# Product stage of a graph kernel in groups of two pairs: gathers sixteen in a row, the first product two pairs ahead, row factors in SBUF

## The chip, the cores and the metric

The kernel runs on one core of a Trainium2 chip. The metric is the device time of one execution in microseconds (us), median of three runs. TensorE is called PE here, VectorE DVE, ScalarE ACT, GpSimd POOL and SyncE SP.

## The reference, cut to what matters

Two graph layers follow one another: three graph convolutions with a residual and a layer norm, and then one layer that filters messages by distance and multiplies them over the edges of each target node. Only the second is touched:

```
bf  = exp(coeff * (dist[:, None] - centers) ** 2)       # 200000 edges x 128
bf  = ssp(bf @ W1 + b1)                                 # ssp(x) = softplus(x) - ln 2
bf  = ssp(bf @ W2 + b2)
msg = h[src] * edge_feat * bf                           # the cut-off factor also depends on dist
agg = segment_prod(msg, dst)                            # dst is sorted
out = ssp(agg @ W3 + b3)
x   = layernorm(x + out)
```

`h[src]` is a gather of 512-byte rows by the source node of each edge. The edges lie in such a way that partition p holds a run of 1564 consecutive ones, so the product over a segment is a chain of multiplications along the free axis of each partition.

## The kernel before

The program has four parts one after another: count tables, three graph convolutions, the product stage, and the output stage. The product stage lies between 2004.2 and 4399.7 us of the profiled execution.

The product stage works in 196 pairs (`PAIRS`) of blocks; a pair is 1024 columns, or 8 edges in each partition. The last pair has one block. For pair f:

- SP loads the distances (L1165), the edge features (L1178), and stores the running products (L1158), in one queue. The load of distances for pair f+4 waits for the first product of pair f.
- POOL issues 8 indirect DMAs (L1198), each of which gathers 128 rows of h into `hgat`, a ring of four pairs (`U`). Before pair f it waits until DVE has multiplied pair f-4 (`s_v`).
- ACT computes the squares (`square`, L1218) and the exponential (`gauss`, L1224), and around each of the two matrix products three further steps: from the first product `excess` and a rest (`rest1`, L1232 and L1234), `exp1` (L1241) and `log1` (L1247); from the second `rest2` (L1255), `exp2` (L1262) and `log2` (L1268). That makes nine instructions of 1024 columns for a pair.
- PE computes the first product `z1` (L1292), 4 matmuls in the trace, and the second `z2`, 34 matmuls in the trace (L1303 for the bias, L1307 for the rest). It takes them in the order z1(f+1), z2(f). `z1` goes into `ps1`, two PSUM banks, and so waits until `rest1` has read the pair before; `z2` goes into `ps2`, two buffers of two banks, and waits for `log1` of its pair and for DVE's product of the pair two before.
- DVE finishes the filter in place in PSUM (`larger`, L1344, and `times_ef`, L1352), multiplies by the gathered rows (`products`, L1361), and then carries the product along the edges (`run_on`): for each of 8 edges one TENSOR_SCALAR (L1379) that writes `factors`, in PSUM bank 6, and one TENSOR_TENSOR (L1382) that multiplies them by the edge's product and writes `rows_e`. Each of them reads what the one before wrote.

Every engine's order is written out by hand. ACT's order for step n is rest1(n), square(n+2), exp1(n), rest2(n-1), log1(n), exp2(n-1), gauss(n+2), log2(n-1), so that most instructions have one of another pair between them and the one whose result they read. DVE's order for pair f is larger(f+1), run_on(2f), times_ef(f+1), products(f+1), run_on(2f+1).

Of the kernel before, what the change touches and what calls it, by code (L numbers as in the profile page):

```python
# [12 lines left out]
ACT = mybir.ActivationFunctionType  # L13

P = 128
N = 6250
E = 200000
D = 128
# [3 lines left out]
C4 = 4  # L22
BLK = P * C4
# [32 lines left out]
PAIRS = -(-NB // 2)  # L56
PBLK = 2 * BLK
width = lambda f: BLK * min(2, NB - 2 * f)
# [7 lines left out]
def gnn(nc, x, src, dst, edge_attr, edge_weight, w1, b1, w2, b2, w3, b3, v1, c1, v2, c2, v3, c3, out):  # L66
# [14 lines left out]
    with outer:  # L81
# [22 lines left out]
        c1_over = sb("c1_over", [D, 1])  # L104
# [1004 lines left out]
        with ExitStack() as ph:  # L1109
            sbt = sb_in(ph)  # L1110
            U = 4
            Q = 4
# [13 lines left out]
            a2 = sbt("a24", [P, V, PBLK])  # L1126
            fa, fb, fixed = sbt("fa", [P, D]), sbt("fb", [P, D]), sbt("fixed", [P, D])
            fa_t, fb_t, ct = sbt("fa_t", [P, P]), sbt("fb_t", [P, P]), sbt("ct", [P, P + 1])
            ps1 = psum[:, 0:PBLK]
            ps2 = [psum[:, PBLK * (1 + r):PBLK * (2 + r)] for r in range(2)]  # L1130
            factors = banks[6].rearrange("p (c d) -> p c d", d=D)
            s_v, s_fac, s_row, s_run, s_link4 = (sem(n) for n in (
                "s_edge_products", "s_factor_ready", "s_row_ready", "s_block_run", "s_link4"))
            s_sq4, s_bas4, s_z14, s_r1, s_e14, s_l14, s_x14 = (sem(n) for n in (
# [16 lines left out]
            with nc.Block() as block:  # L1151
# [40 lines left out]
                @block.gpsimd  # L1192
                def _(pool):
                    for f in range(PAIRS):
                        if f >= U:
                            pool.wait_ge(s_v, f - U + 1)
                        for c in range(width(f) // P):
                            pool.indirect_dma_start(out=hgat[:, f % U, c, :], out_offset=None, in_=x1_d,  # L1198
                                                    in_offset=bass.IndirectOffsetOnAxis(
                                                        ap=edge_src[:, 2 * f + c // C4, c % C4:c % C4 + 1], axis=0)  # L1200
                                                    ).then_inc(s_gt[f % U], 16)
                    for r in range(U):
                        pool.wait_ge(s_rst[r], stored_in(r))
                    pool.indirect_dma_start(out=fixed[:], out_offset=None, in_=run_d,
                                            in_offset=bass.IndirectOffsetOnAxis(ap=e_row[:, 0:1], axis=0)
                                            ).then_inc(s_fg, 16)
                    pool.wait_ge(s_fx, 1)
                    pool.indirect_dma_start(out=run_d, out_offset=bass.IndirectOffsetOnAxis(ap=e_row[:, 0:1], axis=0),
                                            in_=fixed[:], in_offset=None).then_inc(s_fs, 16)
                    pool.wait_ge(s_fs, 16)  # L1210

                @block.scalar
                def _(act):
                    def square(f):
                        if f < PAIRS:
                            part = dist[:, f % Q, 0:width(f)]
                            act.wait_ge(s_di[f % Q], 16 * (f // Q + 1))
                            nc.scalar.activation(part, part, ACT.Square, bias=center[:]).then_inc(s_sq4, 1)  # L1218

                    def gauss(f):  # L1220
                        if f < PAIRS:
                            part = dist[:, f % Q, 0:width(f)]
                            act.wait_ge(s_sq4, f + 1)
                            nc.scalar.activation(part, part, ACT.Exp, scale=COEFF).then_inc(s_bas4, 1)  # L1224

                    def rest1(f):
                        if f < PAIRS:
                            n = width(f)
                            act.wait_ge(s_z14, f + 1)
                            if f >= R:  # L1230
                                act.wait_ge(s_z24, f - R + 1)
                            nc.scalar.activation(excess[:, f % R, 0:n], ps1[:, 0:n], ACT.Relu, bias=c1_over[:]  # L1232
                                                 ).then_inc(s_x14, 1)
                            nc.scalar.activation(a1[:, f % R, 0:n], ps1[:, 0:n], ACT.Relu, bias=c1_turned[:], scale=-1.0  # L1234
                                                 ).then_inc(s_r1, 1)

                    def exp1(f):
                        if f < PAIRS:
                            l = a1[:, f % R, 0:width(f)]
                            act.wait_ge(s_r1, f + 1)  # L1240
                            nc.scalar.activation(l, l, ACT.Exp, bias=soft_max[:], scale=-1.0).then_inc(s_e14, 1)  # L1241

                    def log1(f):
                        if f < PAIRS:
                            l = a1[:, f % R, 0:width(f)]
                            act.wait_ge(s_e14, f + 1)
                            nc.scalar.activation(l, l, ACT.Ln, bias=halves[:], scale=0.5).then_inc(s_l14, 1)  # L1247

                    def rest2(f):
                        if 0 <= f < PAIRS:  # L1250
                            n = width(f)
                            act.wait_ge(s_z24, f + 1)
                            if f >= V:
                                act.wait_ge(s_g4, f - V + 1)
                            nc.scalar.activation(a2[:, f % V, 0:n], ps2[f % 2][:, 0:n], ACT.Relu, bias=soft_max[:],  # L1255
                                                 scale=-1.0).then_inc(s_r2, 1)

                    def exp2(f):
                        if 0 <= f < PAIRS:
                            l = a2[:, f % V, 0:width(f)]  # L1260
                            act.wait_ge(s_r2, f + 1)
                            nc.scalar.activation(l, l, ACT.Exp, bias=soft_max[:], scale=-1.0).then_inc(s_e24, 1)  # L1262

                    def log2(f):
                        if 0 <= f < PAIRS:
                            l = a2[:, f % V, 0:width(f)]
                            act.wait_ge(s_e24, f + 1)
                            nc.scalar.activation(l, l, ACT.Ln, bias=halves[:], scale=0.5).then_inc(s_l24, 1)  # L1268

                    nc.scalar.preload_act_table_set("natural_log_exp_and_others")  # L1270
                    for f in range(2):
                        square(f)
                        gauss(f)
                    for n in range(PAIRS + 1):
                        rest1(n)
                        square(n + 2)
                        exp1(n)
                        rest2(n - 1)
                        log1(n)
                        exp2(n - 1)  # L1280
                        gauss(n + 2)
                        log2(n - 1)

                @block.tensor
                def _(pe):
                    def z1(f, n=PBLK):
                        pe.wait_ge(s_bas4, f.value(1, 1))
                        if f.reg is not None or f.const:
                            pe.wait_ge(s_x14, f.value())
                            pe.wait_ge(s_r1, f.value())  # L1290
                        for a in range(0, n, BLK):
                            last = nc.tensor.matmul(ps1[:, a:a + BLK], v1_sb[:], dist[:, f.ring(Q), a:a + BLK],  # L1292
                                                    start=True, stop=True)
                        last.then_inc(s_z14, 1)

# [14 lines left out]

                    TURNS = (PAIRS - 1 - Q) // Q
                    z1(At(0))
                    pe.wait_ge(s_one, 1)
                    for n in range(Q):
                        z1(At(n + 1))
                        z2(At(n))
                    with pe.Fori(0, TURNS) as it:
                        for h in range(Q):
                            z1(At(Q + h + 1, it, Q))
                            z2(At(Q + h, it, Q))  # L1320
                    for n in range(Q * (TURNS + 1), PAIRS):
                        if n + 1 < PAIRS:
                            z1(At(n + 1), width(n + 1))
                        z2(At(n), width(n))
                    pe.wait_ge(s_fab, 2)
                    nc.tensor.transpose(banks[6][:, 0:P], fa[:], ident[:])
# [5 lines left out]
                def _(dve):  # L1332
# [60 lines left out]
                    for p, part in ((0, c2_hi), (32, c2_mid), (64, c2_lo)):  # L1393
                        last = nc.vector.tensor_copy(c2_b[p:p + 1, :], part[p:p + 1, :])
                    last.then_inc(s_one, 1)
                    larger(0)
                    times_ef(0)
                    products(0)
                    for f in range(PAIRS):
                        larger(f + 1)  # L1400
                        run_on(2 * f)
                        times_ef(f + 1)
                        products(f + 1)
                        run_on(2 * f + 1)
                    last = rows_e[:, (PAIRS - 1) % U, width(PAIRS - 1) // P - 1, :]
                    dve.wait_ge(s_run, NB)
                    nc.vector.memset(ct[:, 0:1], 1.0).then_inc(s_ct, 1)
# [183 lines left out]
```

## Time and profile before

| | us |
|---|---|
| device time, median of 3 runs (4062.43 to 4064.96) | 4063.07 |
| span of the profiled execution, first to last instruction | 4526.7 |
| product stage within that span | 2395.5 |
| all else within that span | 2131.2 |

| engine | busy, us | share of the span |
|---|---|---|
| PE (matmul) | 3408.9 | 75% |
| DVE | 3296.3 | 73% |
| ACT | 2866.3 | 63% |
| POOL | 1926.4 | 43% |

No time for the profiled execution is recorded beside its span, and the span alone is 463.6 us longer than the median of the runs that were timed without the profiler. The two must therefore be kept apart in everything that follows.

A line of a group names the source line, the engine, the operation, what is written and read, and how often; then the busy time and the mean duration of one, and the idle time of the engine just before such instructions with what ended it. In a line of the timeline the first number is the start and the second the busy time, both in us, and the brackets hold the idle time before. "remote" stands for a releaser that the profile can't name, and "issue" for time in which the engine waited for nothing that it shows.

### The profile page before, as it was taken

The numbers are of one execution on the slowest core, as the hardware profiler recorded it, in microseconds if no ns is written. First come the engines' busy times: TensorE is split into PE (matmuls) and PEld (weight loads), VectorE is DVE, ScalarE is ACT, GpSimd is POOL, SyncE is SP. The second block draws the span as 40 slices with busy tenths as digits, with TensorE's granted clock in tenths as the row PEclk, the third lists the DMA queues.
The fourth block names the chain that finished last, engine by engine and source line by source line (L and its number), as shares of the span: only waits on it lengthen the run. The fifth ranks groups of instructions, "written<-read, shape, count | busy, mean of one in ns | idle before, by whom it ended". The sixth has DMA issues, their size and how long they took to land. (4 is left out here: it accounts for less than half of the span.)

```text
span 4526.7 us, 61194 instructions
## 1 busy us (share of the span) xinstructions
PE 3408.9 (75%) x21477; PEld 2773.7 (61%) x21477; DVE 3296.3 (73%) x5075; ACT 2866.3 (63%) x3090; POOL 1926.4 (43%) x1883
## 2 busy tenths in 40 slices
PE   5888889899999999965566666666666666666642
PEld 4777777688888888844445555555555555555542
DVE  9999999755555555545667777777777777777774
ACT  3666665544444454436667777777777777777753
POOL 6222000412102201135556666666666666666633
PEclk9888888899999999987777777877777777777775
DMA  4444333699999999964556666676666666666632
GB/s 139 130 131 132 128 127 128 242 308 305 304 302 307 305 301 313 319 194 134 141 157 182 175 179 178 176 182 176 180 177 176 181 177 180 175 178 179 174 112 59
DMA packets 363341, 876.56 MB, mean 194 GB/s; under 512 B 54730, under 2 KB 213695, under 8 KB 363175
## 3 DMA queue, kind: packets, MB, share of 16 engines
q1 hardware_dynamic: 272471, 739.80, 50.5%
q0 software_dynamic: 59936, 119.71, 13.4%
q10 hardware_dynamic: 30768, 15.26, 1.1%
q8 instruction: 54, 0.88, 0.1%
q14 instruction: 112, 0.92, 0.1%
HBM read 653.46 MB, written 221.09 MB: 193 GB/s over the span
## 5 line engine op out<-in xcount | busy, mean ns | idle before, releaser
L1198 POOL DMA_INDIRECT hgat<-x_rows,edge_src x1564 | 1475.6, 943 | 889.7 <-DVE prod_e L1361 451.9
L898 PE MATMUL psum<-wide,hp 128*128 128x490 f32 x4704 | 1096.2, 394 | 14.8 <-DVE wide L988 14.1
L898 PEld LDWEIGHTS psum<-wide,hp 128*128 128x128 f32 x4704 | 884.1, 189 | 208.0 <-issue 15.7
L821 ACT CAST wide<-gran 128x1470 fp32r<-128x1470 bf16 x336 | 478.1, 1423 | 582.1 <-PE psum L898 562.0
L1303 PE MATMUL psum<-c_b,one_b 96*128 96x512 bf16 x391 | 213.0, 545 | 794.7 <-ACT a L1247 742.0
L988 DVE CAST wide<-gran 128x1960 fp32r<-128x1960 bf16 x336 | 447.2, 1331 | 436.5 <-PE psum L898 403.5
L609 PEld LDWEIGHTS psum<-hi_hot,lo_hot 128*128 128x128 bf16 x7840 | 545.5, 155 | 215.7 <-issue 73.0
L1379 DVE TENSOR_SCALAR psum<-rows_e,edge_same,edge_first 128x128 f32<-128x128 f32 x1564 | 644.9, 412 | 42.5
L1307 PEld LDWEIGHTS psum<-v_sb,excess 128*128 128x128 f32 x3128 | 629.0, 280 | 36.5
L525 ACT CAST stage<-psum 128x490 bf16<-128x490 f32 x784 | 451.2, 576 | 306.4 <-PE psum L609 296.6
L609 PE MATMUL psum<-hi_hot,lo_hot 128*128 128x49 bf16 x7840 | 573.7, 219 | 91.7 <-DVE hi_hot L401 90.3
L1303 PEld LDWEIGHTS psum<-c_b,one_b 96*128 96x128 bf16 x391 | 46.8, 120 | 959.6 <-issue 476.8
L1344 DVE SCALAR_TENSOR_TENSOR psum<-psum,a 128x1024 f32<-128x1024 f32 x196 | 241.0, 1230 | 520.6 <-ACT a L1268 498.7
L1307 PE MATMUL psum<-v_sb,excess 128*128 128x128 f32 x3128 | 615.0, 363 | 0.0
L1307 PE MATMUL psum<-v_sb,a 128*128 128x128 f32 x3128 | 561.6, 339 | 9.6 <-issue 9.6
L1255 ACT ACTIVATE a<-psum,soft_max 128x1024 f32<-128x1024 f32 x196 | 217.7, 1111 | 553.7 <-remote 543.0
L794 POOL DMA_INDIRECT x_sb<-h_rows,last_i x147 | 174.1, 1184 | 898.5 <-DMA h_rows<-h_out 864.4
L398 DVE TENSOR_TENSOR lo_hot<-lo_t,rep_lo 128x8960 bf16<-128x8960 bf16 x112 | 539.6, 4818 | 4.8 <-ACT hi_t L505 4.5
L1307 PEld LDWEIGHTS psum<-v_sb,a 128*128 128x128 f32 x3128 | 533.6, 257 | 10.0 <-issue 10.0
L1382 DVE TENSOR_TENSOR rows_e<-psum,prod_e 128x128 f32<-128x128 f32 x1564 | 455.3, 291 | 53.4
L1292 PE MATMUL psum<-dist,v_sb 128*128 128x512 f32 x782 | 376.7, 603 | 41.7 <-ACT dist L1224 25.7
L560 PE MATMUL psum<-stage,ident_b 128*128 128x490 bf16 x791 | 344.0, 436 | 0.2 <-ACT stage L525 0.2
(218 smaller groups left out, 3655.5 us busy)
## 6 DMA issues: line engine op xcount, KB each, us to landing
gran<-step_counts SPq DMA_DIRECT2D x336, 857.5 KB
dist<-weight_by_step SPq DMA_DIRECT2D x195, 512.0 KB
running_products<-rows_e SPq DMA_DIRECT2D x195, 512.0 KB
step_counts<-stage SPq DMA_DIRECT2D x112, 857.5 KB
ef<-in_edge_attr SPq DMA_DIRECT2D x195, 448.0 KB
hgat<-x_rows,edge_src POOLq DMA_INDIRECT x1564
kn<-keep_and_norm_of_steps SPq DMA_DIRECT2D x48, 490.0 KB
ef<-in_edge_attr SPq DMA_DIRECT2D x171, 64.0 KB
```

The source lines that it names most:

```text
L398: nc.vector.tensor_tensor(lo_hot[:, r], lo_of.unsqueeze(2).to_broadcast([P, 7, P, GS]), rep_lo[:].unsqueeze(1).to_broadcast([P, 7, P, GS]) ...
L525: nc.scalar.copy(stage[:, u % 2, :, g * GS:(g + 1) * GS], banks[f % 4][:, 0:GS * NT].rearrange("p (s h) -> p h s", h=NT)).then_inc(s_ev, 1)
L560: return nc.tensor.matmul(counts, ident_b[:], stage[:, r, :, g * GS:(g + 1) * GS], start=False, stop=False)
L609: last = nc.tensor.matmul(banks[f % 4][:, s * NT:(s + 1) * NT], lo_hot[:, u % 2, g, :, s], hi_hot[:, u % 2, g * GS + s, 0:NT], start=True, ...
L821: nc.scalar.copy(wide[:, i % WIDE, :, NEARC:SB], gran[:, i % RING, :, NEARC:SB]).then_inc(s_wf, 1)
L898: last = nc.tensor.matmul(y, hps[:, 7 * g + t, part, :], wide[:, r, :, t * IS:(t + 1) * IS], start=first, stop=last_)
L988: nc.vector.tensor_copy(wide[:, i % WIDE, :, 0:NEARC], gran[:, i % RING, :, 0:NEARC]).then_inc(s_wn, 1)
L1198: pool.indirect_dma_start(out=hgat[:, f % U, c, :], out_offset=None, in_=x1_d, in_offset=bass.IndirectOffsetOnAxis(ap=edge_src[:, 2 * f + ...
L1292: last = nc.tensor.matmul(ps1[:, a:a + BLK], v1_sb[:], dist[:, f.ring(Q), a:a + BLK], start=True, stop=True)
L1307: last = nc.tensor.matmul(z[:, at:at + D], part[:, f.parity(), at:at + P], v2_sb[:], start=False, stop=part is a1 and c == C4 - 1)
L1379: nc.vector.tensor_scalar(factors[:, c], before, edge_same[:, b, c:c + 1], edge_first[:, b, c:c + 1], ALU.mult, ALU.add).then_inc(s_fac, 1)
L1382: nc.vector.tensor_tensor(rows_e[:, r, e, :], factors[:, c], prod_e[:, f % R, e, :], ALU.mult).then_inc(s_row if c < C4 - 1 else s_run, 1)
```

## The change

- `ps1` becomes two buffers of two banks (banks 0 to 3), `ps2` moves to banks 4 to 7, and `factors` moves from PSUM bank 6 to SBUF.
- PE takes z1 two pairs ahead: z1(f+2), z2(f).
- ACT's order becomes groups of two pairs: all of the second half of a pair, all of the first half of the pair two on, the same for the next pair, then two squares and two exponentials for the pairs six and seven on. `rest1` writes the rest before the excess.
- DVE's order becomes: larger, times_ef and products of a pair together, run_on(2f), the same for the next pair, then three run_on in a row.
- Before every second pair POOL also waits for `s_z24`, the second product of the pair before. It then issues 16 gathers.

```diff
-            ps1 = psum[:, 0:PBLK]
-            ps2 = [psum[:, PBLK * (1 + r):PBLK * (2 + r)] for r in range(2)]
-            factors = banks[6].rearrange("p (c d) -> p c d", d=D)
+            ps1 = [psum[:, PBLK * r:PBLK * (1 + r)] for r in range(2)]
+            ps2 = [psum[:, PBLK * (2 + r):PBLK * (3 + r)] for r in range(2)]
+            factors = sbt("factors", [P, C4, D])
...
                     for f in range(PAIRS):
+                        if f >= 2 and f % 2 == 0:
+                            pool.wait_ge(s_z24, f)
                         if f >= U:
                             pool.wait_ge(s_v, f - U + 1)
...
-                    for n in range(PAIRS + 1):
-                        rest1(n)
-                        square(n + 2)
-                        exp1(n)
-                        rest2(n - 1)
-                        log1(n)
-                        exp2(n - 1)
-                        gauss(n + 2)
-                        log2(n - 1)
+                    for a in range(0, PAIRS, 2):
+                        for f in (a, a + 1):
+                            second_half(f)        # rest2, exp2, log2
+                            first_half(f + 2)     # rest1, exp1, log1
+                        square(a + 6)
+                        square(a + 7)
+                        gauss(a + 6)
+                        gauss(a + 7)
...
                     z1(At(0))
+                    z1(At(1))
...
-                            z1(At(Q + h + 1, it, Q))
+                            z1(At(Q + h + 2, it, Q))
                             z2(At(Q + h, it, Q))
...
-                    for f in range(PAIRS):
-                        larger(f + 1)
+                    for f in range(0, PAIRS, 2):
+                        multiplied(f)             # larger, times_ef, products
                         run_on(2 * f)
-                        times_ef(f + 1)
-                        products(f + 1)
+                        multiplied(f + 1)
                         run_on(2 * f + 1)
+                        run_on(2 * f + 2)
+                        run_on(2 * f + 3)
```

## Rows read from the trace of the kernel before

**Rows 1.** Busy by stretch: PE, PEld, DVE, ACT, POOL; PEclk, DMA share, GB/s.

```profile
2004.20:2325.00 320.80, 172.03 (x806) 130.62 (x806) 175.13 (x365) 200.12 (x195) 173.76 (x184) 0.74 0.53 147
2325.00:4355.00 2030.00, 1362.92 (x6536) 1106.17 (x6536) 1556.48 (x3269) 1590.41 (x1548) 1298.07 (x1376) 0.79 0.67 177
4399.70:4526.70 127.00, 35.07 (x150) 29.01 (x150) 53.47 (x196) 40.63 (x79) 48.37 (x51) 0.54 0.20 57
```

**Rows 2.** Groups by line and shape, 3000 to 3500 us, steady part of the stage.

```profile
L1198 POOL DMA_INDIRECT hgat<-x_rows,edge_src x340 | 320.7, 943 | 179.7 <-issue 91.4 <-DVE prod_e L1361 88.3
L1379 DVE TENSOR_SCALAR psum<-rows_e,edge_same,edge_first 128x128 f32<-128x128 f32 x339 | 139.8, 412 | 9.2
L1382 DVE TENSOR_TENSOR rows_e<-psum,prod_e 128x128 f32<-128x128 f32 x338 | 98.4, 291 | 11.6
```

**Rows 3.** Timeline of one period; POOL's eight gathers run from 3010.16 to 3019.85.

```profile
3010.16 0.94 POOL L1198 DMA_INDIRECT hgat<-x_rows,edge_src  x1 [2.05 <-DVE prod_e L1361]
...
3018.50 1.88 PE L1292 MATMUL psum<-dist,v_sb 128*128 128x512 f32 x4
3018.91 0.94 POOL L1198 DMA_INDIRECT hgat<-x_rows,edge_src  x1 [0.31 <-issue]
...
3021.72 1.11 ACT L1255 ACTIVATE a<-psum,soft_max 128x1024 f32<-128x1024 f32 x1 [2.54 <-remote]
```

**Rows 4.** Timeline in the ragged start, after 24 gathers nearly in a row.

```profile
2179.48 1.01 PE L1292 MATMUL psum<-dist,v_sb 128*128 128x512 f32 x1 [1.09 <-issue]
2180.11 0.94 POOL L1198 DMA_INDIRECT hgat<-x_rows,edge_src  x1 [0.30 <-issue]
...
2181.61 1.01 PE L1292 MATMUL psum<-dist,v_sb 128*128 128x512 f32 x1 [1.11 <-issue]
2184.66 1.11 ACT L1255 ACTIVATE a<-psum,soft_max 128x1024 f32<-128x1024 f32 x1 [14.30 <-remote]
```

**Rows 5.** DVE's timeline in the stage's last microseconds, gathers done.

```profile
4365.47 1.22 DVE L1361 TENSOR_TENSOR prod_e<-hgat,psum 128x1024 f32<-128x1024 f32 x1
...
4373.69 1.22 DVE L1352 TENSOR_TENSOR psum<-psum,ef 128x1024 f32<-128x1024 f32 x1
4374.94 1.22 DVE L1361 TENSOR_TENSOR prod_e<-hgat,psum 128x1024 f32<-128x1024 f32 x1
4376.08 0.41 DVE L1379 TENSOR_SCALAR psum<-rows_e,edge_same,edge_first 128x128 f32<-128x128 f32 x1
```

**Rows 6.** The line of the products over the whole span, minimum, median, maximum in ns.

```profile
L1361 DVE TENSOR_TENSOR prod_e<-hgat,psum x196: 689/1222/1222, 2057.2 to 4392.8; 128x1024 f32<-128x1024 f32 x195, 128x512 f32<-128x512 f32 x1
```

**Rows 7.** ACT's timeline from one `rest2` to the next, in a stretch without idle time.

```profile
2193.80 1.10 ACT L1255 ACTIVATE a<-psum,soft_max 128x1024 f32<-128x1024 f32 x1
...
2195.84 1.14 ACT L1262 ACTIVATE a<-a,soft_max 128x1024 f32<-128x1024 f32 x1
2196.88 1.05 ACT L1224 ACTIVATE dist<-dist 128x1024 f32<-128x1024 f32 x1
...
2202.94 1.11 ACT L1255 ACTIVATE a<-psum,soft_max 128x1024 f32<-128x1024 f32 x1
```

**Rows 8.** ACT's timeline where `log1` stands right behind its own `exp1`.

```profile
2017.77 1.13 ACT L1241 ACTIVATE a<-a,soft_max 128x1024 f32<-128x1024 f32 x1
2018.94 1.15 ACT L1247 ACTIVATE a<-a,halves 128x1024 f32<-128x1024 f32 x1
```

**Rows 9.** DVE groups with all operands in SBUF, whole span.

```profile
L1409 DVE TENSOR_SCALAR fb<-rows_e,part_new,part_one 128x128 f32<-128x128 f32 x1 | 0.3, 343 | 0.0
L1539 DVE TENSOR_TENSOR x_sb<-x_sb,soft 128x128 f32<-128x128 f32 x1 | 0.3, 292 | 0.0
```

**Rows 10.** Gathers and a TENSOR_SCALAR of the convolutions: minimum, median, maximum in ns.

```profile
L794 POOL DMA_INDIRECT x_sb<-h_rows,last_i x147: 938/947/1757, 968.0 to 1994.2; - x147
L1040 DVE TENSOR_SCALAR x_sb<-x_sb,mom,rstd x49: 331/343/536, 1950.8 to 2000.2; 128x128 f32<-128x128 f32 x49
```

More of the change, by code:

```diff
@@ L1231, in rest1 @@
                                 act.wait_ge(s_z24, f - R + 1)
-                            nc.scalar.activation(excess[:, f % R, 0:n], ps1[:, 0:n], ACT.Relu, bias=c1_over[:]
+                            nc.scalar.activation(a1[:, f % R, 0:n], ps1[f % 2][:, 0:n], ACT.Relu, bias=c1_turned[:],
+                                                 scale=-1.0).then_inc(s_r1, 1)
+                            nc.scalar.activation(excess[:, f % R, 0:n], ps1[f % 2][:, 0:n], ACT.Relu, bias=c1_over[:]
                                                  ).then_inc(s_x14, 1)
-                            nc.scalar.activation(a1[:, f % R, 0:n], ps1[:, 0:n], ACT.Relu, bias=c1_turned[:], scale=-1.0
-                                                 ).then_inc(s_r1, 1)
                     def exp1(f):
@@ L1270, in _, with first_half, second_half @@
                     nc.scalar.preload_act_table_set("natural_log_exp_and_others")
+                    def first_half(f):
+                        rest1(f)
+                        exp1(f)
+                        log1(f)
+                    def second_half(f):
+                        rest2(f)
+                        exp2(f)
+                        log2(f)
                     for f in range(2):
@@ L1273, in _ @@
                         gauss(f)
-                    for n in range(PAIRS + 1):
-                        rest1(n)
-                        square(n + 2)
-                        exp1(n)
-                        rest2(n - 1)
-                        log1(n)
-                        exp2(n - 1)
-                        gauss(n + 2)
-                        log2(n - 1)
+                    for f in range(2):
+                        first_half(f)
+                        square(f + 2)
+                        gauss(f + 2)
+                    for f in range(4, 6):
+                        square(f)
+                        gauss(f)
+                    for a in range(0, PAIRS, 2):
[6 more added lines that the diff above has]
+                        gauss(a + 7)
                 @block.tensor
@@ L1287, in z1 @@
                         pe.wait_ge(s_bas4, f.value(1, 1))
-                        if f.reg is not None or f.const:
-                            pe.wait_ge(s_x14, f.value())
-                            pe.wait_ge(s_r1, f.value())
+                        if f.reg is not None or f.const >= 2:
+                            pe.wait_ge(s_r1, f.value(1, -1))
+                            pe.wait_ge(s_x14, f.value(1, -1))
                         for a in range(0, n, BLK):
-                            last = nc.tensor.matmul(ps1[:, a:a + BLK], v1_sb[:], dist[:, f.ring(Q), a:a + BLK],
+                            last = nc.tensor.matmul(ps1[f.parity()][:, a:a + BLK], v1_sb[:], dist[:, f.ring(Q), a:a + BLK],
                                                     start=True, stop=True)
@@ L1312, in _ @@
                     z1(At(0))
+                    z1(At(1))
                     pe.wait_ge(s_one, 1)
                     for n in range(Q):
-                        z1(At(n + 1))
+                        z1(At(n + 2))
                         z2(At(n))
@@ L1318, in _ @@
                         for h in range(Q):
-                            z1(At(Q + h + 1, it, Q))
+                            z1(At(Q + h + 2, it, Q))
                             z2(At(Q + h, it, Q))
                     for n in range(Q * (TURNS + 1), PAIRS):
-                        if n + 1 < PAIRS:
-                            z1(At(n + 1), width(n + 1))
+                        if n + 2 < PAIRS:
+                            z1(At(n + 2), width(n + 2))
                         z2(At(n), width(n))
@@ L1395, in _, with multiplied @@
                     last.then_inc(s_one, 1)
-                    larger(0)
-                    times_ef(0)
-                    products(0)
-                    for f in range(PAIRS):
-                        larger(f + 1)
+                    def multiplied(f):
+                        larger(f)
+                        times_ef(f)
+                        products(f)
+                    for f in range(0, PAIRS, 2):
+                        multiplied(f)
                         run_on(2 * f)
-                        times_ef(f + 1)
-                        products(f + 1)
+                        multiplied(f + 1)
                         run_on(2 * f + 1)
+                        run_on(2 * f + 2)
+                        run_on(2 * f + 3)
                     last = rows_e[:, (PAIRS - 1) % U, width(PAIRS - 1) // P - 1, :]
```

## The prediction

> **What bounds the kernel now.** I read the table first, because its two times don't agree: the profiled span is 4526.7 us and the runs without the profiler take 4063.07. The sum has to be made in the second, so the question is which of the recorded waits are in it.
>
> The stretches come next [rows 1]. In 2325 to 4355 POOL makes 1376 gathers, 8 a pair, so 172 pairs in 2030 us: 11.80 us a pair. In each such period PE is busy 7.9 us, DVE 9.05, ACT 9.25 and POOL 7.5: none is full, so a wait closes the circle. The timeline shows it [rows 3]. PE starts its last matmul group at 3018.50 with 1.88 us of work, yet ACT's rest2, which needs only the second product before that group, starts at 3021.72, behind a releaser that the profile can't name. POOL's last gather ended at 3019.85, 1.87 us earlier. In the ragged start POOL gathers 24 times nearly in a row; PE then takes one matmul every 2.13 us (2179.48 to 2181.61) instead of one every 0.47, and ACT waits 14.30 us for the product, until 3.6 us after the last gather [rows 4]. So while POOL gathers, PE's signals come late, and after some 38 matmuls (what PE issues in one period without stalling) PE itself crawls. With eight gathers POOL, starting 0.25 us after DVE's product, holds the signal for 8 x 1.25 + 1.8 us, which is the period.
>
> Is that in the timed runs? Outside the product stage the profile has 2131.2 us, in parts where PE or DVE is nearly full. That leaves 4063.1 - 2131.2 = 1931.9 for the stage. From its start to the first product are 53.0 us and from the last product to its end 6.9 [rows 6]; the other 195 periods take at most 1872 / 195 = 9.60 us, and 9.50 if 20 us of the median lie around the span. Where gathers are done, DVE runs from product to product in 9.47 us without a gap [rows 5]. So the timed kernel is within 0.13 us of DVE's own pace, and the holding is, as I argue it, a cost of recording PE's instructions. I take 9.55 us for the timed pair. The spacing of gathers (943 ns and 91.4/298 = 307 ns of issue, 1.25 us) [rows 2] would make 9.98 a pair, more than the 9.60 that there is room for, so an unrecorded gather costs at most 1.20.
>
> **The change part by part.** All per pair; 196 pairs.
>
> DVE. Eight TENSOR_SCALAR lose their PSUM output: 412 ns becomes 343, the one row with both operands in SBUF and two scalars per partition [rows 2, 9]. 8 x 0.069 = -0.55. The TENSOR_TENSOR stays: 291 against 292 with both inputs in SBUF. Larger and times_ef now stand next to each other, the second reading the first: such a neighbour starts after 1.25 us and a free one after 1.14 (4373.69 to 4374.94, 4374.94 to 4376.08) [rows 5], +0.11; and a pair has one overlap fewer between run_on and a long instruction, +0.1. DVE: 9.47 - 0.55 + 0.2 = 9.13.
>
> ACT. Its nine instructions take 9.14 us in the old order when nothing holds them (2193.80 to 2202.94), with 1.04 from start to start of exp2 and the free gauss behind it [rows 7]. Where log1 stands right behind its exp1 the distance is 1.17 [rows 8]. The old order has no such neighbours; the new one has three a pair: rest2 and exp2, exp2 and log2, exp1 and log1 (the swap inside rest1 spares the fourth, and the squares come in twos). 3 x 0.13 = +0.39, ACT 9.53. That is now the longest, so what DVE saves is given back here.
>
> Does the new order close a longer circle? Put the group's first rest2 at 0. l2 of its first pair is at 3.5, DVE's product at 7.2; log1 of the pair two on ends at 7.7, so PE's second product starts then. The second pair's rest2 starts at 7.5, its product ends at 14.8, its partner's log1 at 15.3, squares and exponentials at 19.1. PE has 7.9 us of work a pair at the recorded clock, so it ends the last second product near 21 to 23; it is wanted by rest2 at 19.1 + 7.5 = 26.6. POOL starts 16 gathers there and is done by 19 to 20 us later, some 10 us before the products that read them. Nothing in it exceeds ACT's 19.1 a group. z1 two ahead takes a wait off PE that is not late; I cost it at nothing. Its cover is those 3 to 5 us of slack of PE. The queue of SP stays in the same order: its loads of distances wait for a z1 that now comes a pair earlier, its stores for run_on calls that come up to 5 us later; both rings are four deep. Behind POOL's new wait stand only gathers, and behind them DVE's products.
>
> POOL. It was nearly as long as DVE before (up to 9.60), and DVE instructions that work in SBUF alone can get in its way: gathers of the convolutions, beside such instructions of 1.1 to 1.4 us, took up to 1757 ns against 938 [rows 10], and a TENSOR_SCALAR of the new kind up to 536 against 343. Before, every instruction of run_on had a PSUM operand, and the mean gather stayed at 943. Now 16 instructions of 0.3 us a pair have none. At least nothing; at most about half of one instruction, 0.17, in each gather. I take 0.03 for each of eight, nearer the low end because the gaps between such short instructions let POOL in: POOL at most 9.60 + 0.24 = 9.84.
>
> The Trainium skill ("SBUF — State Buffer", section "Who interferes with whom") says that VectorE and GpSimd share one port pair under an exclusive lock, taken by a tensor_scalar between SBUF operands in a two-port mode, and by two SBUF inputs against a GpSimd instruction that reads SBUF. By that rule all of run_on would contend, and by none of it before. The trace agrees as far as the stretched gathers above go; no row has gathers beside many short ones.
>
> So the pair takes between ACT's 9.53 and POOL's 9.84. I take 9.67, 0.12 more than 9.55: +24 us, **4087**. The same against the profile's own time would not hold: 16 gathers in a row hold PE's signals for 20 + 1.8 + 0.25 = 22.0 us a group if PE gets its two pairs done, 11.0 a pair; but PE crawls after 38 matmuls, and then its second pair's 7.9 us come behind, 15.0 a pair. The recorded span may be anything from 4400 to 5150 while the time hardly moves. The ends of the stage change by a few us: the first z1 and z2 are as before.
>
> **The rivals.**
>
> *Less waiting, faster* (B). The neighbours on ACT cost nothing unrecorded, and an unrecorded gather 1.14 or less; then ACT 9.14, DVE 9.13 and slack for each to be late in: 9.2. -0.35 x 196 = -69, 3994. For it: what the 9.55 holds beyond 9.47 is waiting, and DVE loses 0.34. Against: 1.17 against 1.04 is plain in the trace, in parts where nothing is late.
>
> *The holding is real* (C). Then the sixteen are worth it: 11.02 against 11.81, -0.79 x 196 = -155, 3908. Against: 1931.9 us have no room for it. If it is real and PE crawls too (D), 15.0: +3.2 x 196 = +625, 4688.
>
> *DVE and POOL block each other* (E), slower. Each gather waits 0.09, half of a half-overlapped instruction: 1.29 x 8 = 10.3, +0.75 x 196 = +147, 4210. It decides as soon as a gather costs more than ACT's 9.53 / 8 = 1.19, so almost at once. Against: the four-deep ring lets POOL be late, not slow. That is the rule above as a mechanism of this kernel.
>
> *The change doesn't do what it says*: the sixteen gathers are only in a row if POOL is still busy when the next wait is met; with 19.1 us a group and 19.2 to 20 of gathers it never stops, and the wait is empty. It costs the same as the forecast and is in it.
>
> **How the numbers follow.** Forecast 0.47 (its own range 4057 to 4125, from -0.03 and from +0.29 a pair), B 0.20, C 0.13, D 0.05, E 0.15. The range 3985 to 4215 takes in B and nearly all of E and leaves out C and D, about 0.2. Within 0.2% is 8.1 us to either side, about what a measurement of this kernel tells from no change. Faster: B, C and nothing of the forecast, 0.33. Within: the lower fourth of the forecast and a little of B, 0.14. Slower 0.53.
>
> **What would show it.** The TENSOR_SCALAR of run_on at 343 ns or near it: the step on DVE. Starts 1.17 apart at rest2, exp2, log2 and at exp1, log1, and ACT at 19.1 a group where it isn't held: the step on ACT. Mean gathers of 0.95 to 0.98 us and not over 1.03: the forecast and not E. rest2 starting about 2 us after the sixteenth gather in the profile, while the time stays above 4000: the holding is the recorder's. A time near 3908 makes that argument wrong, one near 3994 the cost of neighbours; PE stalls of 2 us in the trace with a time over 4400 would be D.

## The result, and the profile after

The changed kernel takes 4098.39 us (4 runs, 4093.72 to 4099.97) against 4064.02 for the kernel before (4 runs); the ratio is 1.0085, 95% interval 1.0073 to 1.0097. The forecast was 4087. The kernel before ran in 4060 to 4066 us in every later comparison as well.

The profile after shows what the prediction had to infer. This is its head and slice table, and then the groups of DVE and POOL between 2600 and 3600 us, which answer to [rows 2].

```profile
span 4096.5 us, 61336 instructions
PE 3229.8 (79%) x21477; PEld 2600.5 (63%) x21477; DVE 3265.5 (80%) x5075; ACT 2919.0 (71%) x3090; POOL 1960.6 (48%) x1883
...
ACT  3666666544444445444599999999999999999973
POOL 7122200061220121011377777777777777777774
```

```profile
L1200 POOL DMA_INDIRECT hgat<-x_rows,edge_src x792 | 760.4, 960 | 241.4 <-issue 240.8 <-DVE prod_e L1380 0.6
L1398 DVE TENSOR_SCALAR factors<-rows_e,edge_same,edge_first 128x128 f32<-128x128 f32 x791 | 294.2, 372 | 36.7
...
L1401 DVE TENSOR_TENSOR rows_e<-factors,prod_e 128x128 f32<-128x128 f32 x790 | 232.8, 295 | 27.1
...
L1380 DVE TENSOR_TENSOR prod_e<-hgat,psum 128x1024 f32<-128x1024 f32 x99 | 120.9, 1221 | 54.5 <-DMA hgat<-x_rows,edge_src 52.7
```

The span is 4096.5 us, 2 us from the time: recorded executions aren't slow as such. POOL shows only 76% busy between 2600 and 3600 us, but its idle time is all "issue", 304 ns before each gather, and 0.6 us of anything else in 1000. There it never waits: eight gathers are 8 x (0.960 + 0.304) = 10.11 us, the period. The mean gather is 960 ns where it was 943, and the TENSOR_SCALAR has come down from 412 to 372 ns, not to 343. The profile now names gathered rows as what DVE waits for before its products, 52.7 of 54.5 us.

The first and the last gather of the stage stand in one line: minimum, median and maximum in ns, first and last start in us. The timeline shows POOL's only long stall, and ACT with two neighbours that depend on each other.

```profile
L1200 POOL DMA_INDIRECT hgat<-x_rows,edge_src x1564: 940/944/1130, 2001.7 to 3989.3; - x196
```

```profile
2020.59 0.94 POOL L1200 DMA_INDIRECT hgat<-x_rows,edge_src  x1 [0.30 <-issue]
2032.58 0.94 POOL L1200 DMA_INDIRECT hgat<-x_rows,edge_src  x1 [11.05 <-PE psum L1325]
...
3017.86 1.15 ACT L1264 ACTIVATE a<-a,soft_max 128x1024 f32<-128x1024 f32 x1
3019.04 1.15 ACT L1270 ACTIVATE a<-a,halves 128x1024 f32<-128x1024 f32 x1
```

From 2001.7 to 3989.3 are 1563 steps; less the 10.7 us that the wait adds once (11.05 of idle less 0.30 of issue), one step is (1987.6 - 10.7) / 1563 = 1.2648 us. The median gather is 944 as before: some are stretched and most are not. The maximum of 1130 says nothing of this: it is the very first gather, and the kernel before has one like it (1129, below).

### The profile page after: what moved, and what is told of

Its sections match the earlier page's. It is cut to its first block and busy times, and to the rows that moved or that the text cites. A ratio compares the mean times of both kernels' runs of the same rounds, so it can differ in the third digit from the quotient of the medians.

```text
span 4096.5 us, 61336 instructions
## 1 busy us (share of the span) xinstructions
PE 3229.8 (79%) x21477; PEld 2600.5 (63%) x21477; DVE 3265.5 (80%) x5075; ACT 2919.0 (71%) x3090; POOL 1960.6 (48%) x1883
## 5 line engine op out<-in xcount | busy, mean ns | idle before, releaser
L1200 POOL DMA_INDIRECT hgat<-x_rows,edge_src x1564 | 1501.4, 960 | 496.3 <-issue 484.3
L1398 DVE TENSOR_SCALAR factors<-rows_e,edge_same,edge_first 128x128 f32<-128x128 f32 x1564 | 581.0, 372 | 73.3 <-DVE rows_e L1401 1.0
L1321 PE MATMUL psum<-c_b,one_b 96*128 96x512 bf16 x391 | 182.0, 465 | 510.1 <-DVE prod_e L1380 503.4
L1325 PEld LDWEIGHTS psum<-v_sb,excess 128*128 128x128 f32 x3128 | 517.6, 234 | 41.9 <-issue 16.3
L1325 PE MATMUL psum<-v_sb,excess 128*128 128x128 f32 x3128 | 510.2, 317 | 0.0
L1401 DVE TENSOR_TENSOR rows_e<-factors,prod_e 128x128 f32<-128x128 f32 x1564 | 460.9, 295 | 53.6
L1310 PE MATMUL psum<-dist,v_sb 128*128 128x512 f32 x782 | 396.1, 631 | 122.0 <-ACT excess L1236 92.5
L1325 PE MATMUL psum<-v_sb,a 128*128 128x128 f32 x3128 | 479.5, 304 | 0.0
L1325 PEld LDWEIGHTS psum<-v_sb,a 128*128 128x128 f32 x3128 | 450.7, 222 | 0.0
L1380 DVE TENSOR_TENSOR prod_e<-hgat,psum 128x1024 f32<-128x1024 f32 x196 | 238.8, 1218 | 99.2 <-DMA hgat<-x_rows,edge_src 95.3
L300 POOL DMA_INDIRECT rows<-packed_edges,chunk_i x62 | 163.7, 2641 | 282.6 <-DVE hi_b L427 249.3
```

The lines of the kernel that those rows point to most:

```text
L1310: last = nc.tensor.matmul(ps1[f.parity()][:, a:a + BLK], v1_sb[:], dist[:, f.ring(Q), a:a + BLK], start=True, stop=True)
L1325: last = nc.tensor.matmul(z[:, at:at + D], part[:, f.parity(), at:at + P], v2_sb[:], start=False, stop=part is a1 and c == C4 - 1)
L1398: nc.vector.tensor_scalar(factors[:, c], before, edge_same[:, b, c:c + 1], edge_first[:, b, c:c + 1], ALU.mult, ALU.add).then_inc(s_fac, 1)
L1401: nc.vector.tensor_tensor(rows_e[:, r, e, :], factors[:, c], prod_e[:, f % R, e, :], ALU.mult).then_inc(s_row if c < C4 - 1 else s_run, 1)
```

## The experiments

**What the kernel before does in an ordinary execution.** No edit: the same kernel, profiled again.

> The kernel before, unchanged, profiled once more. Theory R (recording the instructions holds PE's signals whenever POOL gathers): the profiled span is again near 4527 us while the time is 4064. Theory S (the execution that was profiled was an unusual one): the span is within 5 us of the time, 4059 to 4064, its product stage takes 9.5 to 9.9 us a pair and shows what closes that period: by my prediction DVE back to back at 9.47 with gathers spaced 1.20 or less, by the rival POOL never idle with gathers spaced 1.24 to 1.25.

Measured 4061.88 (10 runs), span 4060.3, ratio 0.9999 (0.9989 to 1.0008). Groups from 2600 to 3600 us, and the line of the gathers, over the whole span and from 2600 to 3600 us:

```profile
L1198 POOL DMA_INDIRECT hgat<-x_rows,edge_src x801 | 755.8, 944 | 244.2 <-issue 244.2
L1379 DVE TENSOR_SCALAR psum<-rows_e,edge_same,edge_first 128x128 f32<-128x128 f32 x800 | 329.7, 412 | 21.7
...
L1361 DVE TENSOR_TENSOR prod_e<-hgat,psum 128x1024 f32<-128x1024 f32 x100 | 122.2, 1222 | 54.5 <-issue 44.4 <-DVE psum L1352 7.6
```

```profile
L1198 POOL DMA_INDIRECT hgat<-x_rows,edge_src x1564: 940/944/1129, 2001.8 to 3953.3; - x196
...
L1198 POOL DMA_INDIRECT hgat<-x_rows,edge_src x801: 940/944/956, 2600.0 to 3598.8; - x161
```

Theory S, with the rival inside it: POOL is never idle but for issue. (3953.3 - 2001.8) / 1563 = 1.2486 us a gather, 9.99 a pair. The share of busy time points the other way: in these 1000 us ACT is busy for 922.8, DVE for 896.5 and POOL for only 755.8. DVE, in whose pace I had put the period, stands idle before its products for 54.5 us in 1000, as long as in the changed kernel, though here the profile calls most of it "issue". The profile on which the prediction rests is of an execution more than 460 us longer than any other of this kernel here, in which PE's signals were held; the same recorder gave spans of 4060.3 and 4096.5. So the holding is not a cost of recording. It was not met again, and what set it off stays open.

**One part of the change alone: the factors in SBUF.** The kernel before with

```diff
-            factors = banks[6].rearrange("p (c d) -> p c d", d=D)
+            factors = sbt("factors", [P, C4, D])
```

> The kernel before with one part of the change alone: the row factors in SBUF instead of PSUM bank 6. Theory P (POOL sets the period, and SBUF-only DVE instructions stretch its gathers from 943 to about 960 ns): slower by 1564 x 0.017 = 27 us, 4091. Theory D (DVE sets the period at 9.47, and 8 TENSOR_SCALAR lose 0.04 to 0.07 us each): faster by up to 0.3 to 0.55 us a pair as far as ACT's 9.14 lets it, 60 to 65 us, 4000.

Measured 4090.15, ratio 1.0072 (1.0055 to 1.0089): within 1 us of theory P's 4091. DVE's instructions are shorter and the kernel slower.

```profile
L1198 POOL DMA_INDIRECT hgat<-x_rows,edge_src x790 | 760.4, 962 | 240.8 <-issue 240.8
L1379 DVE TENSOR_SCALAR factors<-rows_e,edge_same,edge_first 128x128 f32<-128x128 f32 x788 | 282.7, 359 | 21.4
...
L1361 DVE TENSOR_TENSOR prod_e<-hgat,psum 128x1024 f32<-128x1024 f32 x99 | 120.9, 1221 | 101.2 <-issue 93.3 <-DVE psum L1352 4.9 <-DMA hgat<-x_rows,edge_src 1.2
```

What DVE gains it spends idle before the products: 101.2 us in 1000 where it had 54.5. The gathers are 18 ns longer each, which makes 28 us. No order, no wait and no buffer of the products is changed here, so the place of the factors alone does it.

**The wait left out.** The changed kernel with

```diff
-                        if f >= 2 and f % 2 == 0:
-                            pool.wait_ge(s_z24, f)
```

> The changed kernel without POOL's wait for the second product, so that gathers run up to four pairs ahead and not in groups. Theory P (POOL is never idle after its start, so the wait is empty): within 5 us of the changed kernel except for the 11 us at the start that the wait costs once, 4087 to 4099. A rival by which the grouping itself costs (transfers bunched, 52.7 us of waits for gathered rows and 45.8 for distances in 1000 us): faster by 20 us or more, 4078 or less.

Measured 4085.15, ratio to before 1.0057 (1.0040 to 1.0074), so 13 us under the changed kernel, 11 of them the stall that begins at 2021.5, which is gone. Theory P, though 2 us below its lower end. Beyond these 2 us the grouping of the gathers has no price, and "empty" was wrong only for the start.

**ACT's order.** The changed kernel with

```diff
                         for f in (a, a + 1):
-                            second_half(f)
-                            first_half(f + 2)
+                            rest2(f)
+                            rest1(f + 2)
+                            exp2(f)
+                            exp1(f + 2)
+                            log2(f)
+                            log1(f + 2)
```

> The changed kernel with ACT's order inside a pair mixed, rest2(f), rest1(f+2), exp2(f), exp1(f+2), log2(f), log1(f+2), so that no instruction stands behind the one whose result it reads. Theory A of my prediction (ACT's three neighbours cost 0.39 us a pair and ACT is the longest): faster by up to 0.39 x 196 = 76 us, at least by 30. Theory P (POOL is the longest at 10.11 us a pair): ACT is done 0.39 us earlier and the time stays within 6 us of the changed kernel's.

Measured 4096.63, 1.8 us under the changed kernel, whose own runs lie 6 us apart: theory A falls as a cost of this change. ACT's 0.39 us are there but beside POOL's. From 2600 to 3600 us, 99 pairs, ACT waits 48.9 us in the changed kernel (45.8 for distances, 3.1 for PE) and 92.2 here (81.7 and 10.5), 0.44 us a pair more.

**The groups alone.** The changed kernel with the banks of before, and so with the factors in PSUM, one buffer for the first product and z1 one pair ahead:

```diff
-            ps1 = [psum[:, PBLK * r:PBLK * (1 + r)] for r in range(2)]
-            ps2 = [psum[:, PBLK * (2 + r):PBLK * (3 + r)] for r in range(2)]
-            factors = sbt("factors", [P, C4, D])
+            ps1 = [psum[:, 0:PBLK] for r in range(2)]
+            ps2 = [psum[:, PBLK * (1 + r):PBLK * (2 + r)] for r in range(2)]
+            factors = banks[6].rearrange("p (c d) -> p c d", d=D)
...
-                            z1(At(Q + h + 2, it, Q))
+                            z1(At(Q + h + 1, it, Q))
```

> The changed kernel with the banks of before: the row factors in PSUM bank 6 again, hence one buffer for the first product, which PE takes one pair ahead; the groups of two pairs on ACT, DVE and POOL and POOL's wait stay. Theory P (POOL sets the period; what the change costs is 1564 stretched gathers and one wait at the start): gathers at 1.249 us, time before plus the wait's 11 us, 4070 to 4076. Rival A (ACT's neighbours, 9.53 us a pair, are part of the cost): ACT is still below POOL's 9.99, so only if the groups close a circle of their own is it over 4080.

Measured 4072.12, ratio 1.0026 (1.0016 to 1.0035): 10.6 us over before, inside the expected range, but not by the expected sum. The gathers, again from 2600 to 3600 us, are unstretched. POOL's waits at the start are another matter:

```profile
L1200 POOL DMA_INDIRECT hgat<-x_rows,edge_src x801 | 756.2, 944 | 244.1 <-issue 243.2 <-DVE prod_e L1379 0.9
```

```profile
2026.17 0.94 POOL L1200 DMA_INDIRECT hgat<-x_rows,edge_src  x1 [5.72 <-PE psum L1325]
...
2047.02 0.95 POOL L1200 DMA_INDIRECT hgat<-x_rows,edge_src  x1 [1.19 <-PE psum L1325]
```

Less the issue time they are 6.3 us and not 11. Behind the start of the last gather lie 109.5 us where it was 107.0; the other 2 us or so no trace places. So ACT's neighbours and the groups cost at most 4 us. The first wait is half as long because PE is sooner done: the first pair's second product starts at 2015.99, and in the changed kernel at 2021.48, behind a z1 of the third pair that could not start before 2017.93. So about half of the changed kernel's stall is the price of z1 two pairs ahead. That is read from the two timelines; no run isolates it.

**Which instruction is in the way.** Two kernels from the one before. In the first only the TENSOR_SCALAR works between SBUF operands; in the second only the TENSOR_TENSOR has two inputs in SBUF. Both leave the row factors out of the product.

```diff
+            aside = sbt("aside", [P, C4, D])
...
-                                nc.vector.tensor_scalar(factors[:, c], before, edge_same[:, b, c:c + 1],
+                                nc.vector.tensor_scalar(aside[:, c], before, edge_same[:, b, c:c + 1],
...
+                    nc.vector.memset(banks[6], 1.0)
```

> The kernel before with each TENSOR_SCALAR of run_on writing a tile in SBUF that nobody reads, while the TENSOR_TENSOR multiplies by a constant in PSUM; the row factors are so left out of the product. Theory 1 (the TENSOR_SCALAR between SBUF operands is what gets in the way of the gathers): gathers stretch to about 960 ns as with both moved, 4085 to 4091. Theory 2 (it is the TENSOR_TENSOR with two inputs in SBUF): gathers stay at 944 ns, time at 4062.

```diff
+            aside = sbt("aside", [P, C4, D])
...
-                                nc.vector.tensor_tensor(rows_e[:, r, e, :], factors[:, c], prod_e[:, f % R, e, :], ALU.mult
+                                nc.vector.tensor_tensor(rows_e[:, r, e, :], aside[:, c], prod_e[:, f % R, e, :], ALU.mult
...
+                    nc.vector.memset(aside[:], 1.0)
```

> The kernel before with each TENSOR_SCALAR of run_on writing PSUM as before, while the TENSOR_TENSOR reads a constant tile in SBUF in place of the row factors, so that both its inputs are in SBUF; the row factors are so left out of the product. Theory 1 (the TENSOR_SCALAR is in the way): gathers stay at 944 ns, 4062. Theory 2 (two SBUF inputs are in the way): about 960 ns, 4085 to 4091.

Measured 4061.34, ratio 0.9999 (0.9989 to 1.0008), and 4071.90, ratio 1.0024 (1.0014 to 1.0033). The gathers and the TENSOR_SCALAR of the first, then the gathers of the second, over the whole span and from 2600 to 3600 us:

```profile
L1199 POOL DMA_INDIRECT hgat<-x_rows,edge_src x1564: 939/945/1014, 2000.4 to 3954.6; - x196
...
L1380 DVE TENSOR_SCALAR aside<-rows_e,edge_same,edge_first x1564: 335/346/589, 2036.3 to 3966.0; 128x128 f32<-128x128 f32 x196
```

```profile
L1199 POOL DMA_INDIRECT hgat<-x_rows,edge_src x1564: 940/944/1117, 2001.7 to 3963.1; - x196
...
L1199 POOL DMA_INDIRECT hgat<-x_rows,edge_src x797: 940/944/1061, 2600.2 to 3599.2; - x200
```

Neither theory by itself. The step is 1954.2 / 1563 = 1.2503 us with the TENSOR_SCALAR, +1.7 ns, too little to show in the time, and 1961.4 / 1563 = 1.2549 with the TENSOR_TENSOR, +6.3 ns, which makes the 10 us; together, in the kernel with the factors in SBUF, +18 ns or more. In the first case DVE pays (single instructions up to 589 ns instead of 417) and no gather exceeds 1014. With two SBUF inputs gathers reach 1061 in the middle of the stage, where the kernel before has none over 956; the 1117 is again the first gather. Once every instruction of run_on is of one of the two kinds, POOL finds fewer gaps between them: this reading is argued, the three sizes are measured.

**POOL made shorter.** Seven gathers a pair, the eighth row a constant, in the kernel before, in the changed one, and in the changed one with ACT's mixed order.

```diff
-                        for c in range(width(f) // P):
+                        for c in range(width(f) // P - 1):
...
-                            dve.wait_ge(s_gt[f % U], 16 * (C8 * (f // U) + n))
+                            dve.wait_ge(s_gt[f % U], 16 * ((C8 - 1) * (f // U) + n - 1))
...
+                    for r in range(U):
+                        nc.vector.memset(hgat[:, r, C8 - 1, :], 1.0)
```

> The kernel before with seven gathers a pair instead of eight; the eighth rows are a constant. POOL then needs 8.74 us a pair and stops being the longest. Theory P with my row-wise prices: DVE sets the period at 9.47 us a pair, 196 x (9.99 - 9.47) = 102 us less than before, 3961. Rival (POOL was not the limit): no change, 4062.

> The changed kernel with seven gathers a pair instead of eight; the eighth rows are a constant. POOL needs 8.85 us a pair. By my prediction's step on ACT (three neighbours, 9.53 us a pair, the longest once POOL is shorter): 4098 - 196 x (10.11 - 9.53) = 3985, slower than the kernel before with seven gathers by about 12 us and the wait's 11. Rival (neighbours cost nothing, DVE at 9.13 and ACT at 9.14 set the period): 4098 - 196 x 0.97 = 3908.

> The changed kernel with seven gathers a pair and ACT's order inside a pair mixed, so that no instruction stands behind the one whose result it reads. By the step on ACT: 9.14 a pair on ACT and 9.13 to 9.3 on DVE, 0.25 to 0.39 us a pair less than the same with the neighbours, 49 to 76 us faster than it, 3910 to 3936. Rival (ACT is not the longest even then): within 8 us of it.

Measured 3988.30, 4003.53 and 4004.17, so 27, 19 and at least 68 us over what was expected. Against 4061.71 for the kernel before in the same comparison, the first falls by 73: POOL made shorter makes the kernel shorter. The factor lines of the first two, from 2600 to 3600 us; 8 of them make a pair:

```profile
L1379 DVE TENSOR_SCALAR psum<-rows_e,edge_same,edge_first 128x128 f32<-128x128 f32 x843 | 347.5, 412 | 22.8
```

```profile
L1398 DVE TENSOR_SCALAR factors<-rows_e,edge_same,edge_first 128x128 f32<-128x128 f32 x838 | 305.3, 364 | 39.5 <-DVE rows_e L1401 0.5
```

The periods are 8000/843 = 9.49 us in the first, where DVE waits for nothing, and 8000/838 = 9.55 in the second, where neither ACT nor DVE waits for another engine. Both are what the rows gave for engines not held by POOL, 9.47 for DVE before and 9.53 for ACT after. The time of the first fell by 73 and not by 102: its last gather starts at 3847.8 instead of 3953.3, but of a span of 3985.8, 138 us before the end instead of 107, for DVE now ends about three pairs behind POOL. Mixing ACT's order gains nothing (9.52), against my expectation: DVE is as long, since its TENSOR_SCALAR has 364 ns and 47 of idle time behind a dependence, and larger and times_ef still stand together. So even where POOL is no longer the limit the change has nothing to give: it takes 15 us more than its counterpart.

## Why the prediction was right or wrong

*What bounds the kernel*: wrong. I put the unrecorded period at 9.50 to 9.60 us and concluded that a gather step costs 1.20 at most and DVE's 9.47 sets the pace. It costs 1.2486, and POOL sets it at 9.99. The failure is in the subtraction: I took 2131.2 us outside the stage and 59.9 at its ends from an execution in which PE was held. There 127.0 us lie behind the stage and 53.0 between its start and the first product. In the ordinary execution these are 92.5 (from 3967.8 to 4060.3) and 27.9 (from 2001.8 to 2029.7). That is 60 us taken off too many, 0.31 us for each of 195 periods: 9.60 should have been about 9.90, which is what lies between two products there. What is left to 9.99 comes from POOL's lead, since its gathers run at their own pace through the start. The row with the true price, 943 ns + 307 ns, was read [rows 2], and then set aside because it did not fit.

*The holding*: the conclusion that the timed runs have none of it is right; the reason given, recording, is wrong (spans of 4060.3 and 4096.5). The recorded span was to be 4400 to 5150 and is 4096.5.

*DVE*: 343 ns forecast, 346 in the median but 372 in the mean, so -0.32 a pair instead of -0.55, and what is saved ends as idle time, since POOL sets the period.

*ACT*: exp2 and log2 start 1.18 apart, where [rows 8] had 1.17 for such neighbours, and ACT needs about 9.53 a pair (9.55 where POOL is shorter). As the price of the change it was wrong: it lies wholly beside POOL, e_act gains 1.8 us.

*POOL*: 960 ns, at the low end of the 0.95 to 0.98 that the forecast named; 0.016 a gather where I had 0.03. This is the step that made the direction right. With the true base it is the sum: 1563 x (1.2648 - 1.2486) = 25.3, and the wait at the start 10.7, together 36.0 against 34.4 measured. The forecast's 24 came near in size by luck: a base too low (9.55 for 9.99) and a stretch too large (0.24 for 0.13 a pair) offset each other, and the wait, which I called empty, was left out.

*The Trainium skill's rule* ("SBUF — State Buffer", section "Who interferes with whom") pointed the right way, and the runs say how far it goes. Two SBUF inputs alone stretched the mean gather step by 6.3 ns. A TENSOR_SCALAR between SBUF operands alone stretched it by 1.7 ns while the TENSOR_SCALAR itself reached 589.

*Rivals*: B is out, the time lies above before. C and D are out with the holding. E was the right mechanism at a size five times too large: 0.016 and not 0.09 us a gather. The last, that the wait is empty, holds for all but the start. There it costs 10.7 us, where the prediction had "the first z1 and z2 are as before" and z1 two ahead at nothing.

No version that makes all the gathers beats the kernel before: POOL is busy or issuing from the first gather to the last there. Only with one gather in eight left out is it faster.

## What to carry to other kernels

An engine whose idle time is all "issue" is full: add busy and issue time, times the count, before looking for a wait that closes the period. A profile whose span stands far from the timed runs is of another execution, so let its durations count and not its gaps, and don't subtract its stretches from the time. And before moving a small tile from PSUM to SBUF to make DVE faster, look at what POOL does there: the place in PSUM was keeping DVE out of the gathers' way.

## What the runs showed of the hardware

One gather of 128 rows of 512 bytes takes a step of 1.249 us on POOL, 0.944 and 0.305 of issue, whether 8 stand in a row [rows 3] or 1564. Beside DVE instructions of 0.3 to 0.4 us with a PSUM operand no gather in the middle of the stage exceeds 956 ns (b_again); with every operand of theirs in SBUF the mean is 962 (e_sbuf), though the median stays at 944. The same kernel has been seen in an execution more than 460 us longer, in which ACT had PE's second product only 1.87 us after POOL's gathers paused [rows 3]; the cause is open.
